# A layer-0 graph kernel built turned in the middle slots, with its first steps one slot ahead

### Which function is being tuned?

```python
# _L1_gnn_ref and _L3_gnn_ref
z_l, z_g, v = h @ W_lang.T, h @ W_grav.T, h @ W_V.T
zn  = z_l / jnp.maximum(jnp.linalg.norm(z_l, axis=-1, keepdims=True), EPS)
A_l = jnp.maximum(zn @ zn.T, 0.0) * not_eye
sq  = jnp.sum(z_g * z_g, axis=-1, keepdims=True)
A_g = jnp.exp(-jnp.maximum(sq + sq.T - 2.0 * z_g @ z_g.T, 0.0) / (2.0 * sigma * sigma)) * not_eye
K_l = row_stochastic(A_l * adj)        # divided by its row sum
K_g = row_stochastic(A_g * adj)
K   = w_l * K_l + (1.0 - w_l) * K_g
out = (K @ v) @ W_O.T
...
x = layernorm(x + attention(x, wq, wk, adj, bm))
x = layernorm(x + layer_1(x, adj, ...))
x = layernorm(x + einsum('bnf,nm->bmf', x, adj * adj) + bias)
x = layernorm(x + layer_3(x, adj, ...))
```

### What was edited?

In middle slots the kernel matrix of layer 0 is built in its turned form. A second masked cosine is made in `cosine_start` with the turned mask `adj_off_t`; the row factor, which in the turned matrix varies along the row, is spread by ScalarE and flipped by TensorE (`spread_coef`, `coef_rows`: two flips), and `transpose_k` (four flips) is gone there. ScalarE's `mix_gauss` is gone there, and its factor is applied in VectorE's last operation of `kernel_turned`. `norm_rows`, `gauss` and `kernel_rows` of layer 0 are done at the end of the slot ahead. In a middle slot VectorE's `kernel_rows` stands ahead of `split_xt`, in a seam slot behind it. `w2_hi` now lies in an unused part of a weight buffer.

```diff
+        adj_off_t = sbuf("adj_off_t", [P, NT, nodes])
+        w2_hi = w_lo[0]["l"][:, 2:4, 0:nodes]
+        row_coef = [sbuf(f"row_coef{s}", [P, NT]) for s in range(2)]
...
 # TensorE
+            def coef_rows(s, j):
+                pe.wait_ge(mat_ready[s], j * 3 + 2)
+                for t in range(NT):
+                    last = flip(psum[s][:, 3, nodes + t * P:nodes + (t + 1) * P], squares(M[s][:, 0, :])[:, t, :])
                 last.then_inc(kt_done[s], 1)
...
             def middle_slot(s, js, l, r, jr):
-                norm_rows(r, jr, 0)
                 project_first(s, js, l)
                 project(s, js, l, 0, (2, 3))
-                project(s, js, l, 1, (0, 1))
-                transpose_k(r, jr, 0)
-                project(s, js, l, 1, (2, 3))
+                coef_rows(r, jr)
+                project(s, js, l, 1, (0, 1, 2, 3))
                 mix_values(r, jr, 0)
...
                 values_head(s, l, 1)
+                if l == 0:
+                    norm_rows(s, js, 0)
                 transpose_x(r, jr, 1)
                 values_tail(s, l, 1)
...
             def seam_slot(s, js, l, r, jr, jn):
...
                 transpose_x(r, jn, 0)
+                if l == 0:
+                    norm_rows(s, js, 0)
                 values_tail(s, l, 1)
...
 # ScalarE
             def split_kt(s, j, l):
-                act.wait_ge(kt_done[s], j * 2 + (l + 1))
-                run(ZS[s][:, 0, :], psum[s][:, 3, :]).then_inc(kth_ready[s], 1)
+                if l:
+                    act.wait_ge(kt_done[s], j * 2 + 2)
+                    run(ZS[s][:, 0, :], psum[s][:, 3, :]).then_inc(kth_ready[s], 1)
+                else:
+                    act.wait_ge(k_ready[s], j * 2 + 1)
+                    run(ZS[s][:, 0, :], M[s][:, 3, :]).then_inc(kth_ready[s], 1)
+
+            def spread_coef(s, j):
+                act.wait_ge(row_coef_ready[s], j + 1)
+                run(squares(M[s][:, 0, :])[:, 0:NT, :],
+                    row_coef[s][:].unsqueeze(2).to_broadcast([P, NT, P])).then_inc(mat_ready[s], 1)
...
             def middle_slot(s, js, l, r, jr):
-                gauss(r, jr, 0)
-                mix_gauss(r, jr, 0)
                 split_z(s, js, l, 0, 0)
+                spread_coef(r, jr)
                 split_z(s, js, l, 0, 1)
                 split_kt(r, jr, 0)
...
                 split_xt(r, jr, 1)
+                if l == 0:
+                    gauss(s, js, 0)
                 split_v(s, js, l, 1)
...
             def seam_slot(s, js, l, r, jr, jn):
...
                 split_xt(r, jn, 0)
+                if l == 0:
+                    gauss(s, js, 0)
                 split_v(s, js, l, 1)
...
 # VectorE
             def cosine_start(s, j, l):
                 dve.wait_ge(sym_done[s], j * 2 + (l + 1))
-                stt(halves(M[s][:, 0, :]), psum[s][:, 0:NT, 0:nodes], 0.0, adj_off[:], ALU.max,
-                    ALU.mult).then_inc(masked_ready[s], 1)
+                ins = stt(halves(M[s][:, 0, :]), psum[s][:, 0:NT, 0:nodes], 0.0, adj_off[:], ALU.max, ALU.mult)
+                if l == 0:
+                    ins = stt(halves(M[s][:, 3, :]), psum[s][:, 0:NT, 0:nodes], 0.0, adj_off_t[:], ALU.max,
+                              ALU.mult)
+                ins.then_inc(masked_ready[s], 1)
+
+            def kernel_coef(s, j):
+                dve.wait_ge(cos_ready[s], j * 2 + 1)
+                m, g = halves(M[s][:, 0, :]), halves(M[s][:, 1, :])
+                for n in range(NT):
+                    dve.wait_ge(gauss_ready[s], j * 4 + (n + 1))
+                    stt(m[:, n, :], g[:, n, :], 1.0, adj_off[:, n, :], ALU.min, ALU.mult,
+                        accum_out=deg[s][:, 1, n:n + 1]).then_inc(gmask_ready[s], 1)
+                dve.wait_ge(gmask_ready[s], j * 4 + 2)
+                own(s, j, ts(degm[s][:], deg[s][:], EPS_KERNEL, None, ALU.max))
+                own(s, j, nc.vector.reciprocal(rdeg[s][:], degm[s][:]))
+                own(s, j, stt(coef[s][:], rdeg[s][:, 0, :], mix[0][:, 0:1], degm[s][:, 1, :],
+                              ALU.mult, ALU.mult))
+                tt(row_coef[s][:], coef[s][:], rnq[s][:, 0, :], ALU.mult).then_inc(row_coef_ready[s], 1)
+                own_later(s, stt(g, g, 1.0, adj_off_t[:], ALU.min, ALU.mult))
+
+            def kernel_turned(s, j):
+                m, g = halves(M[s][:, 3, :]), halves(M[s][:, 1, :])
+                dve.wait_ge(kt_done[s], j * 2 + 1)
+                for n in range(NT):
+                    own_later(s, stt(m[:, n, :], psum[s][:, 3, nodes:2 * nodes], rnq[s][:, 0, n:n + 1], m[:, n, :],
+                                     ALU.mult, ALU.mult))
+                own_wait(s)
+                stt(m, g, mix[0][:, 1:2], m, ALU.mult, ALU.add).then_inc(k_ready[s], 1)
...
             def middle_slot(s, js, l, r, jr):
-                kernel_rows(r, jr, 0)
-                kernel_mix(r, jr, 0)
+                kernel_coef(r, jr)
                 split_v(r, jr, 0, 1)
+                kernel_turned(r, jr)
                 split_z(s, js, l, 0, 0)
+                split_kt(r, jr, 0)
                 split_z(s, js, l, 0, 1)
-                split_kt(r, jr, 0)
                 split_z(s, js, l, 1, 0)
...
                 cosine_start(s, js, l)
+                if l == 0:
+                    kernel_rows(s, js, 0)
                 split_xt(r, jr, 1)
...
             def seam_slot(s, js, l, r, jr, jn):
...
                 cosine_start(s, js, l)
                 split_xt(r, jn, 0)
+                if l == 0:
+                    kernel_rows(s, js, 0)
```

More of the change, by code:

```diff
@@ L70, in gnn_stack @@
         adj_off = sbuf("adj_off", [P, NT, nodes])
-        w2_hi = sbuf("w2_hi", [P, NT, nodes], F32R)
+        adj_off_t = sbuf("adj_off_t", [P, NT, nodes])
         w2_lo = sbuf("w2_lo", [P, NT, nodes], F32R)
@@ L217, in gnn_stack @@
         k_ready = sems("k_ready")
+        row_coef_ready = sems("row_coef_ready")
         kt_done = sems("kt_done")
@@ L223, in gnn_stack @@
         x2l_ready = sems("x2l_ready")
-        bias_ready = sems("bias_ready")
         l2_done = sems("l2_done")
@@ L576, in norm_rows @@
             def norm_rows(s, j, l, values_in_bank=True):
-                pe.wait_ge(mat_ready[s], j * 2 + (l + 1))
+                pe.wait_ge(mat_ready[s], j * 3 + (2 * l + 1))
                 if values_in_bank:
@@ L593, in transpose_k @@
                                     halves(M[s][:, 0, :])[:, n, m * P:(m + 1) * P])
+                last.then_inc(kt_done[s], 1)
+            def coef_rows(s, j):
+                pe.wait_ge(mat_ready[s], j * 3 + 2)
+                for t in range(NT):
+                    last = flip(psum[s][:, 3, nodes + t * P:nodes + (t + 1) * P], squares(M[s][:, 0, :])[:, t, :])
                 last.then_inc(kt_done[s], 1)
@@ L1129, in _ @@
             low(adj_rhs_lo[:], adj_rhs, adj_rhs_hi[:]).then_inc(adj_prep, 1)
+            nc.vector.tensor_copy(adj_off_t[:], adj_rhs[:, :, 0:nodes])
             def prepare_adj():
@@ L1139, in prepare_adj @@
                     link(tt(adj_off[:, t, blk], adj_nat[:, t, blk], scratch[t], ALU.subtract))
-                link(nc.vector.tensor_copy(w2_hi[:], w2_full))
-                low(w2_lo[:], w2_full, w2_hi[:])
+                    tt(adj_off_t[:, t, blk], adj_off_t[:, t, blk], scratch[t], ALU.subtract)
+                link(nc.vector.tensor_copy(w2_hi, w2_full))
+                low(w2_lo[:], w2_full, w2_hi)
             def prepare_gates():
@@ L1182, in norm_stats @@
                             dve.wait_ge(stored[s], j * 16)
-                        tt(CUR[s][:, n, :], psum[s][:, 2 + n, :], bias2_row[:], ALU.add).then_inc(bias_ready[s], 1)
-                        dve.wait_ge(bias_ready[s], j * 2 + (n + 1))
+                        own(s, j, tt(CUR[s][:, n, :], psum[s][:, 2 + n, :], bias2_row[:], ALU.add))
                         src = CUR[s][:, n, :]
@@ L1392, in kernel_mix @@
                 for n in range(NT):
-                    dve.wait_ge(gmix_ready[s], j * 4 + (2 * l + n + 1))
+                    dve.wait_ge(gmix_ready[s], j * 2 + (n + 1))
                     ins = stt(m[:, n, :], m[:, n, :], coef[s][:, n:n + 1], g[:, n, :], ALU.mult, ALU.add)
@@ L1398, in split_kt @@
                 dve.wait_ge(kth_ready[s], j * 2 + (l + 1))
-                low(ZS[s][:, 2, :], psum[s][:, 3, :], ZS[s][:, 0, :]).then_inc(ktl_ready[s], 1)
+                low(ZS[s][:, 2, :], psum[s][:, 3, :] if l else M[s][:, 3, :],
+                    ZS[s][:, 0, :]).then_inc(ktl_ready[s], 1)
             def add_kv(s, j, l, n):
```

### What did one profiled run look like?

One profiled execution on the slowest core, in us unless ns is written; L12 is line 12 of the kernel. 1 busy time (PEld: TensorE's weight loads), 2 busy tenths in 40 slices (PEclk: granted clock), 3 DMA queues, 4 the chain that ended last, 5 costly groups with the idle time before them and its releaser, 6 DMA issues.

```text
span 1926.3 us, 30834 instructions
## 1 busy us (share of the span) xinstructions
PE 1902.7 (99%) x11260; PEld 1660.1 (86%) x11260; DVE 1556.1 (81%) x4207; ACT 1285.5 (67%) x2588; POOL 137.3 (7%) x199
## 2 busy tenths in 40 slices
PE   7999999999999999999999999999999999999998
PEld 6888888888888888888888888888888888888886
DVE  5678888888888888878888888888878888888886
ACT  5566757576675866757576675866667576675754
POOL 0000010100001000010100001000000100001010
PEclk9999999999999999999999999999999999999999
DMA  4100010010101001010010101001010000101000
GB/s 153 55 12 12 1 45 1 12 34 12 34 1 45 1 12 34 1 45 1 12 34 12 34 1 44 1 12 34 1 45 1 25 21 12 34 1 45 1 12 34
DMA packets 23671, 44.45 MB, mean 23 GB/s; under 512 B 2656, under 2 KB 2912, under 8 KB 23520
## 3 DMA queue, kind: packets, MB, share of 16 engines
q1 hardware_dynamic: 22672, 42.21, 6.5%
q10 hardware_dynamic: 848, 0.26, 0.1%
HBM read 25.70 MB, written 16.78 MB: 22 GB/s over the span
## 4 chain that ended last, share of the span: by engine, by line
PE 97%; DVE 2%; ACT 1%; DMA 0%; issue 0%; ACTq 0%; POOLq 0%; POOL 0%; DVEq 0%
PE psum L501 20%; PE psum L534 18%; PE psum L347 10%; PE psum L355 8%; PE psum L573 6%; PE psum L566 6%; PE psum L567 6%; PE psum L458 6%; PE psum L351 5%; PE psum L462 3%; PE psum L549 3%; PE psum L615 2%; PE psum L616 2%; PE psum L622 2%; DVE zs L1112 1%; DMA full<-in_L_gnn_wk_dram 0%
## 5 line engine op out<-in xcount | busy, mean ns | idle before, releaser
L534 PE MATMUL psum<-zs,xs 128*128 128x512 f32 x1024 | 286.9, 392 | 0.5 <-DVE zs L1112 0.5
L762 ACT ACTIVATE zs<-psum 128x512 fp32r<-128x512 f32 (+1 forms) x456 | 234.9, 531 | 69.9 <-PE psum L355 47.0
L1112 DVE TENSOR_TENSOR zs<-psum,zs 128x512 fp32r<-128x512 f32 (+1 forms) x456 | 253.7, 608 | 15.4 <-ACT zs L762 15.3
L534 PEld LDWEIGHTS psum<-zs,xs 128*128 128x128 f32 x1024 | 192.1, 188 | 39.6 <-DVE zs L1112 0.9
L355 PE MATMUL psum<-ident,full 128*128 128x128 f32 x1348 | 194.1, 275 | 11.7 <-DMA full<-in_L_gnn_wk_dram 10.7
L355 PEld LDWEIGHTS psum<-ident,full 128*128 128x128 f32 x1348 | 154.7, 141 | 47.5 <-issue 10.7
L762 ACT ACTIVATE full<-psum 128x512 f32<-128x512 f32 (+1 forms) x320 | 141.4, 461 | 45.8 <-PE psum L534 45.8
L534 PE MATMUL psum<-zs,vs 128*128 128x512 f32 x512 | 158.0, 390 | 0.0
L762 ACT ACTIVATE full<-full,last_shift,last_rstd 128x512 f32<-128x512 f32 x63 | 48.0, 809 | 151.4 <-DVE last_shift L1224 148.8
L458 PE MATMUL psum<-vs,zs 128*128 128x512 f32 x512 | 140.2, 396 | 0.5 <-ACT vs L762 0.5
L347 PE MATMUL psum<-vs,zs 128*128 128x512 f32 x504 | 136.3, 392 | 0.0
(11 more groups left out here) (199 smaller groups left out, 4717.0 us busy)
## 6 DMA issues: line engine op xcount, KB each, us to landing
full<-in_x_dram SPq DMA_DIRECT2D x32, 512.0 KB, 4.7
out_dram<-full SPq DMA_DIRECT2D x31, 512.0 KB, 3.0
full<-in_L_gnn_W_grav_dram SPq DMA_DIRECT2D x2, 1024.0 KB, 7.7
full<-in_L_gnn_W_O_dram SPq DMA_DIRECT2D x2, 1024.0 KB, 5.3
full<-in_L_gnn_W_V_dram SPq DMA_DIRECT2D x2, 1024.0 KB, 5.3
full<-in_L_gnn_W_lang_dram SPq DMA_DIRECT2D x2, 512.0 KB, 5.3
full<-in_L_gnn_W_lang_dram SPq DMA_DIRECT2D x1, 1024.0 KB, 5.1
out_dram<-full SPq DMA_DIRECT2D x2, 256.0 KB, 2.0
```

The lines of the kernel that those rows point to most:

```text
L534: last = mm(bank, x[s][:, e, cols], both_kinds(s, lo, e), start=(part == 0 and n == 0), stop=(part == 1 and n == 5))
L762: return nc.scalar.activation(dst, src, func, **kw)
L1112: return tt(dst, src, plain(hi), ALU.subtract)
```

### What were the times without the change?

| what | before |
|---|---|
| median of 3 runs | 1930.89 us |
| the profiled execution, its own time | 1928.11 us |
| its span | 1926.3 us |
| TensorE busy | 1902.7 us (99%) |
| VectorE busy | 1556.1 us (81%) |
| ScalarE busy | 1285.5 us (67%) |
| granted TensorE clock | 0.999 |
| chain that ended last | 97% TensorE, 2% VectorE, 1% ScalarE |

### What did the forecast say?

TensorE, 99% busy, was taken to set the end, losing time only where VectorE's chain through last_shift makes it wait at layer2. 15 x 2.05 = 31 us plus under 1 us gave 1930.9 + 32 = 1963 us, 1946 to 1978 in 8 of 10 cases.

### Did it help?

Run time went up by 1.9%.

The changed kernel takes 1968.38 us (median of 4 runs, 1966.62 to 1968.66) against 1930.99 us before. The ratio is 1.0194, with an interval of 1.0176 to 1.0212, so it is slower by 37.4 us or 1.9%.

The account below looks back on a forecast made before the run.

Parts of the forecast that it names:

- VectorE's work ahead of last_shift has only 0.1 us to spare: Middle slot: VectorE works without a marked gap from cosine rows to last_shift, so added work beyond about 0.1 us delays layer2.
- 1.5 us more VectorE work: Middle slot, VectorE's chain: new mask, products, sum and wait against two old mix operations, 1.5 us more.
- the masked Gaussian: VectorE's chain in a middle slot: a full-width turned Gaussian mask, put at 0.68 us by the row of that width.
- the two products: VectorE's chain in a middle slot: two half-width products, 0.42 us each, from kernel_rows' 0.47 less its accumulator.
- the final sum: VectorE's chain in a middle slot: a full-width final addition, put at 0.7 us.
- the small product: VectorE's chain in a middle slot: a small product with its wait, put at 0.2 us.
- the two old operations: VectorE's chain in a middle slot: the two old mix operations that the change replaces, together 0.88 us.
- The moved kernel_rows helps only the second middle slot: Moved kernel_rows (0.9 us) goes ahead of split_xt into 1.57 us of idle; after a seam slot it still follows split_xt.
- The fewer flips bring nothing: TensorE, middle slots: two of four flips go, about 0.2 us per slot, but TensorE then waits at layer2 all the same.
- the sum: Total over VectorE's added work: 15 x 2.05 = 31 us, plus under 1 us elsewhere, 1930.9 + 32 = 1963 us.
- the per-slot terms: Growth per turn after the spare 0.1 us: first middle slot about 1.4 us, second about 0.65, in fifteen turns.
- The start and the first turn: Outside the fifteen turns with the last_shift chain: together they add under 1 us.

### Why was the prediction right, and where it was short?

**The main cause.** The change is slower because it puts about 1.6 us of VectorE time, net of what it takes out, ahead of the operation that releases `layer2` (by way of last_shift, the shift of the last layer norm, and `split_x2` on ScalarE), in a stretch where only 0.04 us was to spare. Of the 37.4 us, about 35 lie in the middle slots: 15 times 1.58 us in the first of a turn (25.17 to 26.75 us), and 15 times 0.79 us in the second (25.14 to 25.93 us). TensorE, which never waited at `layer2` before, waits there 27.2 us in 30 slots, and 7.6 us more at the new coefficient rows. The first turn is the counter-proof. It has no last layer norm, and in the kernel before `layer2` starts 1.67 us after the first half of `split_x2` ends; there the first middle slot grew by 0.45 us, at the coefficient rows alone, and the second became 0.31 us shorter.

**"VectorE's work ahead of last_shift has only 0.1 us to spare": right, and it was even less.** An extra operation of 0.68 us in the kernel before made it 17.7 us slower when it stood ahead of last_shift, 0.6 us in each of 30 slots. It made no difference (ratio 0.9999, 0.9988 to 1.0009) when it stood just behind. A busy share of 81% told neither. The 0.1 us was read from the end of the first half of `split_x2` to the start of `layer2`. That distance is 0.09 us, and it is still 0.05 us where TensorE waits for `split_x2`; so 0.04 us of it was to spare.

**"1.5 us more VectorE work": right, slightly small.** From the cosine rows to last_shift the changed kernel takes 13.36 us where it took 11.75, so 1.61 us. Records on VectorE overlap by some 0.08 us, so what an operation adds is the distance from its start to the next start. By that count the masked Gaussian is 0.60 us (put at 0.68), the two products with the wait behind them 0.90, the final sum 0.67 (put at 0.7) and the small product 0.08 (put at 0.2), against 0.80 us for the two old operations (put at 0.88). That is 1.45 us. The other 0.17 us was put at nothing: the four rest operations that follow take 2.59 us instead of 2.42. VectorE now reads the rounded kernel matrix as its second operation after making it. ScalarE has finished rounding it at 1066.07, and VectorE starts at 1066.10 where it could have gone on at 1065.92.

**"The moved kernel_rows helps only the second middle slot": right, but it is not free elsewhere.** With the norm rows, the Gaussian and the cosine rows put back at the start of the slot, the first middle slot stayed at 26.73 us and the second rose to 26.75 us; the kernel took 10.5 us more, and the second middle slots alone 12.3 us. The seam slots with l = 0, which had grown by 0.12 us each or 1.8 us in all, were back at 32.27 us. So this growth comes with the move, and the prediction had put it at nothing. How it divides among the moved steps is not shown.

**"The fewer flips bring nothing": right where `layer2` waits.** In a kernel without the turned mask of the Gaussian and without the two flips of the row factor, TensorE still waited at `layer2`, 26.0 us in 30 slots. What TensorE saves ahead of a wait only makes the wait longer. In the first turn, where nothing waits at `layer2`, the second middle slot did become shorter, from 25.09 to 24.78 us.

**What the sum did not have: the trip of the row factor.** VectorE makes the factor, ScalarE spreads it, TensorE flips it and VectorE reads it back, 1.14 us from the start of the small product to the first use. The sum went by VectorE's own work only. That the time still came out near was luck in this step: VectorE has 1.28 us of work in the same stretch, so its own work ends last by 0.14 us. This was seen only when one of them was cut: without the turned mask of the Gaussian alone, 0.6 us of VectorE time, the kernel gained 3.5 us and not the 20 expected. Without mask and trip it gained 20.8 us between medians, and 18.6 us when each is counted from the kernel before that was measured beside it. With the flips one projection later on TensorE, it lost 6.9 us.

**The terms that were too small.** The middle slots were put at 15 x 2.05 = 31 us and came to 35.2; the per-slot terms were 1.4 and 0.65 us and measured 1.58 and 0.79. The start and the first turn were put under 1 us. The start alone came to 3.2 us in the two profiled executions, of which the change owns about half. Three kernels with the old start reached their first slot at 87.7, 89.2 and 89.4 us, and five with the new start at 89.3 and at 90.9 to 91.3 us. Between the fastest of each it is 1.6 us. The new start makes the turned mask (a copy of 0.42 us ahead of the first weight split, and two small subtractions), and in three of the five executions the granted clock fell in it, as the last section describes. In the other two it did not, and they were no faster, so how the 1.6 us divides stays open. The other 1.6 us is between executions. The forecast of 1963 us was 5 us low, within its range.

The Trainium skill, in Perfetto Trace Analysis (Optimization Strategies), advises that when the matmul engine waits for others, one should "optimize those engines that are blocking the critical path". The trace agrees, and sharpens it: the engine that blocked was VectorE, but an operation of 0.68 us cost 17.7 us ahead of last_shift and nothing behind it.

### What carries over to other kernels?

When TensorE is busy for 99%, look for the release with the least slack, here a `split_x2` whose first half ends 0.09 us before `layer2` starts, and follow its chain back to an engine that works without a gap. Every operation ahead of that point costs nearly its length, and every one behind it may be free. Not all of such a distance is to spare: what is left of it where the engine does wait (here 0.05 us) has to be taken off. A change that takes TensorE work away and pays for it on such a chain loses, however small the VectorE share looks. Where work is handed round over three engines while the first goes on working, price both paths: cutting either alone may show nothing, so leave out both in one run before calling a cost disproved.

### What did the runs show of the hardware?

In the start, the granted TensorE clock fell in the changed kernel and not in the kernel before. The windows from 36 to 44 us of the kernel before and then of the changed kernel (us, then busy time of TensorE, its weight loads, VectorE, ScalarE and GpSimd, then granted clock, DMA share and GB/s):

```profile
36.00:44.00 8.00, 6.38 (x30) 5.16 (x31) 3.83 (x13) 5.15 (x13) 0.00 (x0) 1.00 0.40 131
```

```profile
36.00:44.00 8.00, 6.40 (x31) 5.20 (x31) 4.82 (x13) 3.08 (x8) 0.00 (x0) 0.79 0.43 131
```

The products at the beginning of this stretch, in the kernel before and in the changed kernel:

```profile
36.95 1.17 PE L347 MATMUL psum<-zs,w1vo_hi 128*128 128x512 f32 x4 [1.23 <-DVE w0g_lo L1161]
```

```profile
39.35 1.95 PE L351 MATMUL psum<-zs,w1vo_hi 128*128 128x512 f32 x4 [1.60 <-DVE w0g_lo L1188]
```

TensorE had waited 1.60 us for VectorE's weight splits just ahead, where it had waited 1.23 us before, and its next products took 1.95 us for four instead of 1.17 us. A granted clock of 0.79 is a mean over the stretch of the two levels, 2.4 and 1.2 GHz. The Trainium skill, in TensorE: Matmul & The Clock Gate (What's actually happening), states that the gate is seen at half and at full rate only. The trace agrees: from the first of these four products to the first of the next group it is 1.75 us instead of 1.01. In the kernel with the coefficient rows later, TensorE waited 1.66 us at the same place and the products took 1.17 us, so the wait by its length does not decide it.

Sixteen products of the start, of mixed widths, in the kernel before and in the kernel with the extra operation ahead of last_shift, which differs only in later slots:

```profile
15.04 2.76 PE L378 MATMUL psum<-zs 128*128 128x512 f32 x16 [0.50 <-DVE zs L1112]
```

```profile
15.08 4.52 PE L378 MATMUL psum<-zs 128*128 128x512 f32 x16 [0.44 <-DVE zs L1112]
```

They took 2.76 us in one and 4.52 us in the other. The granted clock reads 1.00 in both stretches (14 to 22 us). So 1.8 us of the start can differ between executions of the same code; differences of this size should be read from the slots and not from the spans.
